# Splitting GpSimd's multiplication of the attention probabilities into 7, 5 and 4 heads

**Trace summary.** One profiled execution on the slowest core, in us unless ns is written; L12 is line 12 of the kernel. 1 busy time (PEld: TensorE's weight loads), 2 busy tenths in 40 slices (PEclk: granted clock), 3 DMA queues, 4 the chain that ended last, 5 costly groups with the idle time before them and its releaser, 6 DMA issues.

```text
span 687.7 us, 14930 instructions
## 1 busy us (share of the span) xinstructions
PE 652.4 (95%) x4539; PEld 565.7 (82%) x4602; DVE 619.8 (90%) x1697; ACT 553.8 (81%) x1322; POOL 509.2 (74%) x794
## 2 busy tenths in 40 slices
PE   8799999999999999999999999999999999999873
PEld 7588888888888888888888888888888888888652
DVE  4858999999989999998989999898999989899995
ACT  5768888888988888898888889888888988888653
POOL 3268787788778778878877887887797788778440
PEclk9989999999999999999999999999999999999996
DMA  6365656555465644656555554655456575455410
GB/s 202 107 164 136 155 133 159 130 141 161 107 172 134 153 132 123 159 129 172 133 145 130 136 159 123 178 135 142 129 129 158 127 184 133 113 136 142 137 53 15
DMA packets 169998, 94.68 MB, mean 138 GB/s; under 512 B 5568, under 2 KB 165184, under 8 KB 169920
## 3 DMA queue, kind: packets, MB, share of 16 engines
q1 hardware_dynamic: 169920, 93.73, 52.9%
HBM read 49.14 MB, written 44.56 MB: 136 GB/s over the span
## 4 chain that ended last, share of the span: by engine, by line
PE 48%; DVE 21%; POOL 18%; issue 7%; ACT 4%; DMA 1%; DVEq 0%; another core or an unknown queue 0%; SPq 0%; POOLq 0%; ACTq 0%
PE score_ps L1040 11%; POOL prob L420 8%; POOL g_lo L413 6%; PE free_ps L1024 6%; DVE prob L777 4%; PE score_ps L1066 4%; PE score_ps L1062 3%; PE g_ps L918 3%; PE score_ps L1063 3%; DVE rowsum L781 3%; PE v_ps L990 3%; PE g_ps L920 3%; PE g_ps L919 3%; PE v_ps L991 2%; PE v_ps L992 2%
## 5 line engine op out<-in xcount | busy, mean ns | idle before, releaser
L413 POOL TENSOR_TENSOR g_lo<-g_full,g_hi 128x308 fp32r<-128x308 f32 x240 | 195.6, 815 | 74.2 <-ACT g_full L519 73.2
L420 POOL TENSOR_TENSOR prob<-prob,rowrcp 128x924 f32<-128x924 f32 (+1 forms) x128 | 160.2, 1252 | 6.5 <-DVE rowrcp L786 6.4
L1040 PE MATMUL score_ps<-vp,prob_t 128*128 128x128 f32 (+1 forms) x1280 | 153.7, 275 | 1.6 <-DVE prob L777 1.6
L1040 PEld LDWEIGHTS score_ps<-vp,prob_t 128*128 128x128 f32 (+1 forms) x1280 | 147.9, 192 | 2.4 <-DVE prob L777 2.4
L495 ACT ACTIVATE g_hi<-g_ps 128x308 fp32r<-128x308 f32 x244 | 106.9, 438 | 11.2 <-PE g_ps L920 5.4
L770 DVE TENSOR_REDUCE rowmax<-score_ps 128x12 f32<-128x924 f32 (+1 forms) x128 | 96.0, 791 | 14.6 <-PE score_ps L1066 14.5
L562 ACT ACTIVATE ht<-free_ps 128x512 bf16<-128x512 bf16 x64 | 38.2, 597 | 85.3 <-PE free_ps L1087 85.3
L519 ACT ACTIVATE g_full<-g_ps 128x308 f32<-128x308 f32 x240 | 106.2, 442 | 0.0
L781 DVE TENSOR_REDUCE rowsum<-prob 128x12 f32<-128x924 f32 (+1 forms) x128 | 95.3, 785 | 11.7 <-ACT prob L547 11.6
L777 DVE TENSOR_TENSOR prob<-score_ps,rowmax 128x924 f32<-128x924 f32 (+1 forms) x128 | 100.7, 788 | 0.0
L918 PE MATMUL g_ps<-ctx_hi,at_hi 96*128 96x308 f32 x244 | 96.0, 393 | 4.9 <-ACT g_full L519 3.8
(11 more groups left out here) (117 smaller groups left out, 1432.2 us busy)
## 6 DMA issues: line engine op xcount, KB each, us to landing
vp<-vp_dram SPq DMA_DIRECT2D x64, 576.0 KB, 5.2
vp_dram<-vst SPq DMA_DIRECT2D x64, 308.0 KB
vp_dram<-vst SPq DMA_DIRECT2D x32, 256.0 KB
vp_dram<-vst SPq DMA_DIRECT2D x32, 180.0 KB
x_in<-x_dram SPq DMA_DIRECT2D x16, 256.0 KB, 4.9
vp_dram<-vst SPq DMA_DIRECT2D x32, 128.0 KB
out_dram<-out_sb SPq DMA_DIRECT2D x16, 256.0 KB, 4.8
vp<-vp_dram SPq DMA_DIRECT2D x64, 40.0 KB, 5.1
```

The costliest lines, as they stand in the source:

```text
L413: pool.tensor_tensor(lo, g_full[:, n % 2, :].rearrange("p (b k) -> p b k", b=GROUP), hi.bitcast(F32), ALU.subtract).then_inc(g_split, 1)
L420: pool.tensor_tensor(part, part, rowrcp[:, j % 2, h0:h1].unsqueeze(2) .broadcast_to([128, h1 - h0, KEYS]), ALU.mult).then_inc(p_ready, 1)
L1040: last = pe.matmul(y_ps, prob_t[0:P_ROWS[c], c, :], vp[0:P_ROWS[c], s, c, :], start=(c == 0), stop=(c == P_CHUNKS - 1))
```

**Timings so far.**

| What | Value |
|---|---|
| Time, median of 3 (lowest to highest) | 691.05 us (690.58 to 691.52) |
| Profiled execution: its own time | 689.52 us |
| Profiled execution: span | 687.7 us |
| Busy: TensorE, VectorE, ScalarE, GpSimd | 652.4 us (95%), 619.8 us (90%), 553.8 us (81%), 509.2 us (74%) |
| Chain that ended last, by engine | PE 48%, DVE 21%, POOL 18%, issue 7%, ACT 4% |
| In that chain, by line | POOL prob L420 8%, POOL g_lo L413 6%, PE free_ps L1024 6% |

**Task.**

```
def xattn(x, context, Wq, Wk, Wv, Wo, bo):          # x (64,128,128), context (64,77,96)
    q, k, v = x @ Wq, context @ Wk, context @ Wv    # 16 heads of 64
    sim = einsum('bhid,bhjd->bhij', q, k) * 64 ** -0.5
    attn = softmax(sim, axis=-1)                    # (64,16,128,77)
    out = einsum('bhij,bhjd->bhid', attn, v)
    return out.transpose(0, 2, 1, 3).reshape(B, Nq, 1024) @ Wo + bo

x = x + xattn(layernorm(x), ctx_768, Wq, Wk, Wv, Wo, bo)
h = layernorm(x)
gate, up = silu(bitlinear(h, w_gate)), bitlinear(h, w_up)
return x + bitlinear(gate * up, w_down)
# bitlinear: rows of the input rounded to 8-bit steps, weights to -1, 0, 1 times one scale
```

**Patch.** GpSimd multiplies the probabilities of a batch in three instructions (heads 0 to 6, 7 to 11, 12 to 15) instead of two (0 to 11, 12 to 15). The first two stand next to each other in its order, where the part of 12 heads stood, and both wait for the first reciprocal. TensorE's first transposes wait for the first part of the batch alone; the second and third for all three.

```diff
+P_PARTS = ((0, 7, 0), (7, 12, 0), (12, HEADS, 1))
+PT_NEEDS = (1, 3, 3)
...
-                def probabilities(n, h0, h1):
+                def probabilities(n):
                     if runs(i):
-                        pool.wait_ge(rcp_done, i * 2 + n + 1)
+                        h0, h1, part_of = P_PARTS[n]
+                        pool.wait_ge(rcp_done, i * 2 + part_of + 1)
                         part = prob[:, j % 2, h0:h1, :]
                         pool.tensor_tensor(part, part, rowrcp[:, j % 2, h0:h1].unsqueeze(2)
                                            .broadcast_to([128, h1 - h0, KEYS]), ALU.mult).then_inc(p_ready, 1)
...
                 split_next_g(2)
-                probabilities(0, 0, 12)
+                probabilities(0)
+                probabilities(1)
                 split_next_g(3)
-                probabilities(1, 12, HEADS)
+                probabilities(2)
...
@@ transpose_p(n), n == 0 @@
-                            pe.wait_ge(p_ready, b * 2 + 2)
...
@@ transpose_p(n), every n @@
+                        pe.wait_ge(p_ready, b * 3 + PT_NEEDS[n])
                         c0, c1 = PT_FILLS[n]
```

**Estimate beforehand.** TensorE, busy 95% of the span, was taken as the bound. Added GpSimd work at group starts, 2.2 us, less 0.4 us for the end, gave about +1.8 us and a little for waits: 692.9 us, range 690.4 to 695.6 us.

**Effect.** About level: a run takes 0.19% more time than it did.

| | Before | After |
|---|---|---|
| Median, 20 runs each | 690.15 us (687.98 to 691.87) | 691.48 us (690.46 to 692.63) |
| Ratio after to before | | 1.0019 (95%: 1.001 to 1.0027), +1.3 us |
| Profiled execution: time, span | 689.52, 687.7 us | 690.49, 688.7 us |
| POOL, PE, DVE busy | 509.2, 652.4, 619.8 us | 516.1, 653.1, 624.5 us |
| POOL's share of the chain that ended last | 18% | 22% |

GpSimd's groups by shape after the change answer to the earlier trace rows; columns as there.

The account below looks back on a forecast made before the run.

Parts of the forecast that it names:

- the outcome that it gave 0.38: Whole kernel: the changed kernel's time stays within 0.2% of the time before; chance 0.38.
- In the steady state the first transposes don't wait for the probabilities: TensorE mid-span: a batch's last part ends at 301.36 us, its transposes start at 302.00 us, behind other TensorE work.
- An added instruction costs about 145 ns: GpSimd, one added instruction per batch: about 145 ns each besides 1.8 ns per column; 64 make 9 us of GpSimd time.
- About 30 crossings in 15 groups: Group starts where the chain runs through GpSimd's added instruction: at most 4.3 us in all, half taken for slack, 2.2 us.
- the two places named: A group's first step: scores waiting for the last g_lo, and TensorE waiting for the late second normalisation's rounded result.
- the scores' wait for the last g_lo: Start of a group: scores wait for the last g_lo, which stands behind the split part; 0.39 us in one place.
- The end of the pipeline: Near a pipeline end, the first four transposes can run during the later parts: 0.3 to 0.5 us gained once.
- the forecast of +1.8 us: Whole kernel: 2.2 us lost at group starts less 0.4 us won at the end, so about +1.8 us.

**Why the prediction was right, and which of its terms were mis-sized.**

The main cause of the measured outcome, 1.3 us or 0.19% slower, is the one GpSimd instruction added in the first step of each group of four batches. From the third g_lo part of that step on GpSimd has no idle time, and second normalisation, VectorE's rounding and TensorE's transpose wait for it one after the other. Each group start put TensorE back by 0.12 to 0.15 us in the changed kernel, 1.69 us over twelve. With the 12 heads cut in those steps alone, and no early release, it was 0.13 to 0.16 us each, 1.70 us in all; with them cut in the three other steps alone TensorE moved by 0.02 us at most at these places and 0.28 us in all. A single delay of 0.75 us on GpSimd in such a step put TensorE 0.73 us back, in both kernels that had it. Against this stands the early release, with which the changed kernel gained 0.76 us at the last batch. That the times agree is shown for the profiled executions (0.94 us by the trace, 0.97 us by their times). Whole times don't single out the first step so clearly: the kernel cut in the other steps alone took 691.73 us, ratio 1.0032, which is about 2.2 us, and its trace shows only 1.1 us of them. The forecast gave its largest chance, 0.50, to a kernel slower by over 0.2%; the measured 0.19% lies just inside the outcome that it gave 0.38.

- "In the steady state the first transposes don't wait for the probabilities, so the early release brings nothing there": right. The early release alone showed no drift, and in the changed kernel all parts were done 0.47 us before the first transpose (301.98 and 302.45 us).
- "An added instruction costs about 145 ns": right as its length in the step that counts (1.84 us for both parts, 1.69 us for the whole). Averaged over all batches the two parts took 217 ns more than the whole. In a group's last step they took 2.05 us, with a g_lo instruction before them that was shorter by 0.30 us, and TensorE lost hardly anything by it.
- "About 30 crossings in 15 groups, half of them with slack, so 2.2 us": right in size, 0.14 us in each group, which is 2.1 us in 15. But the half was a guess that fell right by luck. It isn't that half of the crossings have slack: of the two places named, the second normalisation pays in full in every group, and the scores' wait for the last g_lo, named first, took about 0.03 us per group in the changed kernel.
- "The end of the pipeline gives 0.3 to 0.5 us once, and that is all that is removed": this is the term that was mis-sized. At the full clock the release won 0.76 us at the last batch in the changed kernel, and 0.66 us with two parts as before. It also won before that: between batches 51 and 61 the changed kernel lost 0.12 us, and the same kernel with all transposes waiting for all parts lost 0.47 us. Measured by itself, with two parts as before, the early release brought a ratio of 0.9986, with medians only 0.15 us apart.
- What the prediction didn't have: the cut costs far more at the end than in the middle. All three parts with the transposes waiting for all of them took 694.59 us, ratio 1.0067, about 4.6 us and twice the 2.2 us. In the last groups nothing covers the added instructions. And the last projection, the multiplication of the last batch's probabilities with the folded values, ran with half of TensorE's clock, 4.21 us in place of 2.40 us, and so did the transposes before it. So beside the cut the kernel with the release was about 3.3 us faster than the one without it (1.0067 less 1.0019), the difference in clock included, and the forecast of +1.8 us came near +1.3 us because two terms at the end, a cost that was left out and a gain that was sized too small, cancel each other. That is luck.

What stays open is why the granted clock falls to half before the last projection in some executions and not in others. The early release doesn't decide it: with the release alone the profiled execution had the half clock (the projection took 2.89 us), and with the cuts in the other steps and no release it had the full clock (2.40 us). The time of the start doesn't decide it either: 669.75 us went with half, 670.26 us with full. So it isn't shown that the release kept the changed kernel's 2.40 us, nor how many of its other 19 executions had them. The mean granted clock of a whole execution can't say, as a kernel with 0.984 had 2.40 us and another with 0.984 had 2.89 us. It does show that executions of one kernel differ: in the 21 executions of the kernel before that were timed beside the kernels with the delay it was 0.987 in 11 and 0.982 in 9 (689.5 and 690.8 us on average). The Trainium skill, page "TensorE: Matmul & The Clock Gate", Part 1, says the hardware's activity window is free-running and does not reset when a kernel starts. No run here shows where that window lies, and no run moved the end by known amounts over a wider range.

**What to carry to other kernels.**

Before cutting an instruction to release its consumer earlier, look at whether the consumer waits for it in the steady state; if not, only the fixed cost is left. That cost counts not by the engine's idle share (here a quarter of the span was idle) but at the one step of the period in which the engine has none: compare the start of one instruction per batch in two traces, and the step at which the distance grows in every period names the place. Look for what repeats: two executions also drift apart by some tenths of a microsecond on their own. Time the start and the end of a pipeline apart from its middle. Here the last batch alone, with its exposed wait and the half clock, cost the kernel with the cut and no release 2.6 us, more than the 2.1 us of fifteen groups.

**What the runs showed of the hardware.**

- Last projection, 10 chunks: 2.40 us at the full granted clock, 4.21 us at half (granted clock 0.50 from 672 to 676 us). In that trace the clock fell at about 669.4 us, while TensorE waited 1.42 us for the last probabilities. A wait of the same 1.42 us in another kernel (the 12 heads cut in the last three steps of each group) went without a fall.
- VectorE's rounding of the hidden layer (128x512, f32 in memory) takes 0.42 us where it begins before GpSimd's instruction or together with it. In the last step of each group it took about 0.91 us after the change, since it now came just behind the start of a g_lo instruction. Before the change it was the g_lo instruction there that took longer, 1.08 us in place of 0.78 us. Before and after:

```profile
307.25 1.08 POOL L413 TENSOR_TENSOR g_lo<-g_full,g_hi 128x308 fp32r<-128x308 f32 x1 [0.58 <-ACT g_full L519]
307.26 0.42 DVE L719 TENSOR_SCALAR hbuf<-hbuf,hscale 128x512 f32<-128x512 f32 x1
```

```profile
307.69 0.78 POOL L416 TENSOR_TENSOR g_lo<-g_full,g_hi 128x308 fp32r<-128x308 f32 x1 [0.42 <-ACT g_full L524]
307.87 0.89 DVE L724 TENSOR_SCALAR hbuf<-hbuf,hscale 128x512 f32<-128x512 f32 x1
```

  Its mean went from 527 to 640 ns, 7 us over the span. The same shift in the kernel whose heads were cut in the last three steps of each group alone (621 ns) went with a drift of 0.02 us per group, so this isn't the cause of the drift. The Trainium skill, page "GPSIMD Engine Reference", section Key points, says that GpSimd shares its SBUF interfaces with VectorE and contends with VectorE instructions in a 2-port performance mode or with two SBUF inputs. The trace agrees that the two hinder each other, with 0.89 us against 0.42 us; it doesn't show the mode of the rounding.
- 22 GpSimd fills of one column, 96 ns each by the trace, took 0.75 us together, 34 ns each from start to start. A short instruction's length is no measure of the delay that a row of them makes.
